# Writing out a batch loop of graph attention, with constant waits carried by the instructions

## The diff under test

The loop is written out as Python repetition, so that each of the seven turns has its own instructions; batch numbers and waited-for values become constants. The helper with the stand-alone wait and the increment of `gates` is gone: each `wait_ge` comes directly before the instruction that it belongs to, and the build attaches it there where the instruction can carry it. The arithmetic on tiles, the order of the work, the drains and the buffers are the same.

```diff
-    def __init__(self, sem, each):
-        self.sem, self.each, self.n, self.batch = sem, each, 0, None
-
-    def value(self, n=None):
-        n = self.n if n is None else n
-        return n if self.batch is None else self.batch * self.each + n
...
+    def __init__(self, sem):
+        self.sem, self.n = sem, 0
+
+
+def run_segments(run):
 
     run(PROLOGUE)
-    with eng.Fori(0, B - 1) as b:
-        enter_loop(counts, b)
+    for _ in range(B - 1):
         run(LOOP)
-        leave_loop(counts)
     run(EPILOGUE)
...
-def stand_alone_wait(eng, sem, value, gates):
-
-    eng.wait_ge(sem, value)
-    eng.sem_inc(gates, 1)
...
-            with sp.Fori(0, B - 1) as b:
-                enter_loop(counts, b)
+            for b in range(B - 1):
                 for c in range(2, NC + 2):
-                    load_chunk(x1[bass.ds(b + 1 + c // NC, 1)].rearrange("o (k p) d -> p (o k) d", p=P), c)
+                    load_chunk(x1[b + 1 + c // NC].rearrange("(k p) d -> p k d", p=P), c)
...
             def wait(count, n=None):
-                stand_alone_wait(pe, count.sem, count.value(n), gates)
+                pe.wait_ge(count.sem, count.n if n is None else n)
...
             def wait(count, n=None):
-                stand_alone_wait(dve, count.sem, count.value(n), gates)
+                dve.wait_ge(count.sem, count.n if n is None else n)
```

More of the change, by code:

```diff
@@ L681, in attention_layers @@
         px = ctx.enter_context(nc.psum_tensor("px", [P, BANK], F32))
-        gates = sem("gates")
         const_in = sem("const_in")
@@ L726, in attention_layers @@
         CONSTS = 10
-        ROWS = LOOP.blocks
-        PAIRS = LOOP.pairs
-        TASKS = LOOP.tally
         @block.sync
@@ L745, in _ @@
                 sp.dma_start(tile, src).then_inc(const_in, 16)
[L746 to L750, removed]
+            low_c = Count(low_ready)
+            read_c = Count(xn_psum)
+            done_c = Count(x_done)
+            sent_c = Count(x_out)
             def wait(count):
-                stand_alone_wait(sp, count.sem, count.value(), gates)
+                sp.wait_ge(count.sem, count.n)
             def mirror_halves(unit, g):
@@ L789, in _ @@
                         mirror_halves(unit, g)
-                dst = out[bass.ds(b, 1)].rearrange("o (k p) d -> p (o k) d", p=P)
+                dst = out[b].rearrange("(k p) d -> p k d", p=P)
                 for c in range(NC):
@@ L797, in _ @@
                 wait(sent_c)
-                sp.dma_start(xb[:], x1[bass.ds(b + 1, 1)].rearrange("o (k p) d -> p (o k) d", p=P))\
+                sp.dma_start(xb[:], x1[b + 1].rearrange("(k p) d -> p k d", p=P))\
                   .then_inc(xb_in, 16)
-                leave_loop(counts)
             dst = out[B - 1].rearrange("(k p) d -> p k d", p=P)
@@ L813, in _ @@
         def _(pool):
[L814 to L821, removed]
+            norms = Count(var_ready)
+            xb_c = Count(xb_in)
+            copied_c = Count(back_copied)
+            rc_c = Count(rc_ready)
+            sr_c = Count(sr_ready)
+            tr_c = Count(tr_ready)
+            mr_c = Count(mr_ready)
             def wait(count, n=None):
-                stand_alone_wait(pool, count.sem, count.value(n), gates)
+                pool.wait_ge(count.sem, count.n if n is None else n)
             def run_task(name, unit, c):
@@ L901, in run_segment @@
                 mr_c.n += segment.adds
-            run_segments(pool, counts, run_segment)
+            run_segments(run_segment)
         @block.tensor
         def _(pe):
[L908 to L925, removed]
+            xin_c = [Count(xin_in[c]) for c in range(2)]
+            xr_c = Count(x_ready)
+            xn_c = Count(xn_ready)
+            xt_c = Count(xt_ready)
+            zt_c = Count(zt_ready)
+            hc_c = Count(hc_ready)
+            halves_c = Count(halves_in)
+            hn_c = Count(hn_ready)
+            lr_c = Count(lr_ready)
+            sr_c = Count(sr_ready)
+            read_c = Count(scores_read)
+            exp_c = Count(exp_ready)
+            copied = {"act": Count(pt_act), "dve": Count(pt_dve)}
+            back_c = Count(back_copied)
+            ot_c = Count(ot_ready)
+            z_c = Count(z_ready)
             px_copied = [None]
             def wait(count, n=None):
-                stand_alone_wait(pe, count.sem, count.value(n), gates)
+                pe.wait_ge(count.sem, count.n if n is None else n)
             def wait_copy(row, q):
@@ L1099, in _ @@
             pe.wait_ge(slopes_set, 1)
-            run_segments(pe, counts, run_segment)
+            run_segments(run_segment)
         @block.scalar
         def _(act):
[L1105 to L1120, removed]
+            xn_c = Count(xn_psum)
+            xt_c = Count(xt_psum)
+            zt_c = Count(zt_psum)
+            proj_c = Count(proj_psum)
+            hc_c = Count(hc_ready)
+            low_c = Count(low_ready)
+            hn_c = Count(hn_psum)
+            right_c = Count(right_psum)
+            sr_c = Count(sr_ready)
+            lr_c = Count(lr_ready)
+            read_c = Count(scores_read)
+            tr_c = Count(tr_ready)
+            pv_c = Count(pv_ready)
+            back_c = Count(back_ready)
+            out_c = Count(out_done)
             def wait(count, n=None):
-                stand_alone_wait(act, count.sem, count.value(n), gates)
+                act.wait_ge(count.sem, count.n if n is None else n)
             def next_of(count):
@@ L1143, in run_task @@
                         slice((2 * c + 1) * BANK, (2 * c + 2) * BANK)
-                    if low_c.n or low_c.batch is not None:
+                    if low_c.n:
                         wait(low_c)
@@ L1243, in run_segment @@
                 out_c.n += segment.pairs
-            run_segments(act, counts, run_segment)
+            run_segments(run_segment)
         @block.vector
         def _(dve):
[L1250 to L1259, removed]
+            high_c = Count(high_ready)
+            mid_c = Count(mid_ready)
+            scores_c = Count(scores_ready)
+            lift_c = Count(lift_ready)
+            mr_c = Count(mr_ready)
+            tr_c = Count(tr_ready)
+            pv_c = Count(pv_ready)
+            out_c = Count(out_done)
+            exp_c = Count(exp_ready)
             where = [None]
             def wait(count, n=None):
-                stand_alone_wait(dve, count.sem, count.value(n), gates)
+                dve.wait_ge(count.sem, count.n if n is None else n)
             def next_of(count):
@@ L1379, in _ @@
             last.then_inc(slopes_set, 1)
-            run_segments(dve, counts, run_segment)
+            run_segments(run_segment)
 def build(nc, x, xt, adj, w0, a0, whd, bh, wod, bo, gamma, beta, w2, a2, w3, a3, out):
```

## The computation

```python
x = layernorm(x + L0(x))   # a gated sum, all batches at once
x = layernorm(x + L1(x))   # 4 heads of GAT, then a fifth GAT ("GAT2") over their outputs:
#   scores = h @ h.T; where(mask, scores, NEG); softmax; attn @ h + b; leaky_relu; layernorm
x = layernorm(x + L2(x))   # additive: e = left[:, None] + right[None, :]; leaky_relu(0.01); mask; softmax; att @ Xw
x = layernorm(x + L3(x))   # the same with leaky_relu(0.2)
```

## Baseline

| | |
|---|---|
| time, median of 3 | 5901.94 us (5892.9 to 5911.97) |
| the profiled execution | 5898.7 us, span 5896.9 us |
| mean granted TensorE clock | 0.965 |
| instructions | 163797 |
| TensorE matmul (PE) busy | 5353.8 us, 91% |
| VectorE (DVE) busy | 4219.7 us, 72% |
| ScalarE (ACT) busy | 3775.6 us, 64% |
| GpSimd (POOL) busy | 1881.5 us, 32% |
| chain that ended last | PE 72%, issue 8%, DVE 5%, ACT 4%, DVEq 4%, POOLq 2% |

### One profiled run, no edit

One profiled execution on the slowest core, in us unless ns is written; L12 is line 12 of the kernel. 1 busy time (PEld: TensorE's weight loads), 2 busy tenths in 40 slices (PEclk: granted clock), 3 DMA queues, 4 the chain that ended last, 5 costly groups with the idle time before them and its releaser, 6 DMA issues.

```text
span 5896.9 us, 163797 instructions
## 1 busy us (share of the span) xinstructions
PE 5353.8 (91%) x52610; PEld 4553.0 (77%) x52610; DVE 4219.7 (72%) x7321; ACT 3775.6 (64%) x5553; POOL 1881.5 (32%) x1724
## 2 busy tenths in 40 slices
PE   8499899989999898998989899998989989899966
PEld 7388787877788787887878777886878878787755
DVE  5666577667776778667786677767787677866766
ACT  3265567566766767666676667667576675766665
POOL 4300034042510525024250434206150152503366
PEclk9699999999999999999999999999999999999988
DMA  5200000000000000000000010000000001000000
GB/s 176 58 13 9 16 13 9 9 9 20 9 9 9 11 22 5 13 9 15 18 5 13 6 24 9 9 9 10 19 9 13 6 12 24 5 13 5 13 1 5
DMA packets 124202, 97.07 MB, mean 16 GB/s; under 512 B 94432, under 2 KB 97248, under 8 KB 123360
## 3 DMA queue, kind: packets, MB, share of 16 engines
q1 hardware_dynamic: 123360, 86.24, 5.9%
HBM read 35.35 MB, written 8.91 MB: 8 GB/s over the span
## 4 chain that ended last, share of the span: by engine, by line
PE 72%; issue 8%; DVE 5%; ACT 4%; DVEq 4%; POOLq 2%; POOL 1%; ACTq 0%; DMA 0%; SPq 0%
PE po L1059 23%; PE tp L1039 23%; PE pss L1027 10%; PE pss L1028 10%; DVEq L255 3%; ACT rows L1228 2%; POOLq L255 2%; DVE rows L1314 2%; PE px L985 2%; PE px L1047 2%; DVE pt L1326 1%; PE px L1002 1%; ACT pss L1208 1%; PE px L959 1%; PE px L969 1%
## 5 line engine op out<-in xcount | busy, mean ns | idle before, releaser
L1039 PE MATMUL tp<-ident,rows 128*128 128x128 f32 x14336 | 1992.8, 279 | 244.5 <-DVE pt L1326 193.5
L1326 DVE COPY pt<-tp 128x512 f32<-128x512 f32 x2048 | 1339.6, 686 | 957.7 <-PE tp L1039 942.3
L1228 ACT ACTIVATE rows<-rows,nm 128x2048 f32<-128x2048 f32 x896 | 1794.6, 2003 | 327.8 <-DVE nm L1314 315.3
L1039 PEld LDWEIGHTS tp<-ident,rows 128*128 128x128 f32 x14336 | 1611.8, 143 | 508.6 <-issue 457.7
L1059 PE MATMUL po<-pt,hn 128*64 128x128 f32 x28672 | 1805.4, 280 | 57.5 <-ACT ot L1189 57.3
L1059 PEld LDWEIGHTS po<-pt,hn 128*64 128x64 f32 x28672 | 1591.3, 139 | 217.3 <-issue 217.1
L1181 ACT COPY pt<-tp 128x512 f32<-128x512 f32 x1536 | 841.8, 590 | 708.9 <-PE tp L1039 702.1
L863 POOL TENSOR_TENSOR rows<-sr,mask 128x2048 f32<-128x2048 f32 x256 | 1049.2, 4101 | 154.1 <-PE tp L1039 145.9
L1027 PE MATMUL pss<-ha 128*128 128x512 f32 x2560 | 1064.5, 416 | 27.5 <-issue 13.9
L1028 PE MATMUL pss<-ha,hb 128*128 128x512 f32 x2560 | 1012.0, 395 | 0.0
L1314 DVE CUSTOM_DVE_ANT_0 rows<-pss,mask,nm 128x1024 f32<-128x1024 f32 x640 | 821.5, 1284 | 203.1 <-issue 201.2
(11 more groups left out here) (108 smaller groups left out, 3220.2 us busy)
## 6 DMA issues: line engine op xcount, KB each, us to landing
hb<-ha SPq DMA_DIRECT2D x160, 128.0 KB, 2.3
ha<-hb SPq DMA_DIRECT2D x160, 128.0 KB, 2.3
adjb<-in_adj SPq DMA_DIRECT2D x32, 512.0 KB, 5.4
xin<-x SPq DMA_DIRECT2D x34, 128.0 KB, 2.3
xb<-in_x SPq DMA_DIRECT2D x16, 256.0 KB, 2.9
x<-t SPq DMA_DIRECT2D x16, 256.0 KB, 2.4
xb<-x SPq DMA_DIRECT2D x8, 512.0 KB, 3.9
out<-xb SPq DMA_DIRECT2D x32, 128.0 KB, 3.3
```

The source lines that it names most:

```text
L1039: last = nc.tensor.transpose(tp[q % 2][:, r * P:(r + 1) * P], rows[:, row.slot, jb * P:(jb + 1) * P], ident[:])
L1228: nc.scalar.activation(rows[:, row.slot, :], rows[:, row.slot, :], ACT.Exp, scale=-1.0, bias=nm[:, row.place, 1:2], accum_out=rs[:, row.pl ...
L1326: nc.vector.tensor_copy(pt[:, CH * q:CH * (q + 1), row.k % SLOTS, :], tp[q % 2][:].rearrange("p (j n) -> p j n", n=P)).then_inc(pt_dve, 1)
```

## Timing with the edit

Run time went down by 1.7%.

The kernel after takes 5799.59 us (5796.88 to 5802.93), the kernel before on the same chip 5898.52 us: a ratio of 0.9829, 95% interval 0.9811 to 0.9848. That is 99 us, 1.7%, faster. The forecast was 5747 us.

What follows compares the result with a forecast made beforehand. TensorE was taken to bound the GAT rows and a chain of handoffs, with nothing saturated, the additive rows. Savings of 85, 65 and 5 us sum to 155, so 5902 - 155 = 5747 us, range 5640 to 5845.

Steps and rivals of the forecast that it cites:

- Handoffs in the additive rows: Additive rows, 32 a turn: four exposed waits, about 0.12 us saved in each, 110 us in seven turns, taken as 85.
- The 0.18 us that the forecast added up from VectorE's queue: VectorE's queue, one wait to the next: 0.02 + 0.07 + 0.04 + 0.05 = 0.18 us.
- 0.5 less a margin: Additive rows: 0.5 us saved a row, cut from 110 to 85 us since VectorE leaves less in the first layer.
- Saturated rows: Rows where TensorE is saturated: 0.1 us saved at weight loads in each of about 650 rows, 65 us.
- The 0.17 us ahead of weight loads: Saturated rows: weight loads stand 0.17 us behind the queue before a group of turns, part covered by running matmuls.
- Prologue and epilogue: Prologue and epilogue, before and behind the seven turns: 5 us more saved.
- The rival: TensorE: late straight code or waits holding back loads lose 67 us plus fetch stalls, 5960 us; slower by over 0.3%: 0.07.

## Afterwards

### Why the prediction was right, and which of its terms were not

**Direction and range: right.** Faster was forecast at 0.87, 5640 to 5845 us, and 5799.59 us was measured, 99 us less than before on the same chip, where 155 us were forecast. The sum has the right sign with wrong terms in it, and one that it lacked.

**The main cause.** About half of the gain is the loop and about half is the place of the waits, with their increments. With the seven turns written out with constants, but all waits still alone in the queue with their increment, the kernel took 5845.5 us against 5896.8: 51 us. In the traces these are some 20 us of branches back, 26 us in the last additive layer, where the clock differs, and some 10 us of arithmetic at most. Putting the waits on the instructions as well, where they can be carried, and dropping the increments gives the other 46 us: 16 in the first additive layer, 13 in the epilogue, 9 in head 0, 5 in GAT2, a few in the other heads, and none in the last additive layer, where by an estimate (below) the clock took back some 10 us that the waits gave. In the first additive layer it is VectorE's waits: 591.1 us with only these on the instructions, 591.3 with all engines', 607.4 with none's. In total time VectorE's alone seem to be enough (5803.1 us), but 20 of the 47 us outside the last additive layer are missing there, and a better clock in that layer (729.8 us against 744.5) makes up for them.

**Left out: the branch back.** The forecast priced a loop's waits and never looked at its end. Six times TensorE's branch took 3.56 to 3.81 us and left it idle for 2.19 to 2.48 us among rows where it is otherwise busy throughout. The three rows from there took 24.4 to 26.2 us in place of 21.9, 20 us in six. With the loop cut to two passes of three turns the stall was left only at the one branch that went back. It stood in the trace of before as 2.39 us of idle "issue" ahead of one matmul. VectorE's and GpSimd's next instruction also came 2.5 to 3.1 us behind their own branch, but TensorE works without a gap once it has started again (6.00 of 6.00 us from 1404 to 1410), so its own stall is what counts.

**Handoffs in the additive rows, forecast at 85 us: the mechanism held, the size didn't.** Between VectorE's halves the gap was 0.325 us with a register's value, 0.252 us with a constant, and 0.141 us on the instruction; from VectorE's maximum to the start of ScalarE's exponential 0.13 us became 0.04. The 0.18 us that the forecast added up from VectorE's queue is the first of these differences, register arithmetic included. So a wait costs here about what was assumed (0.12), 0.09 to 0.18 us where it is exposed. But few are: the two additive layers gave 41 us together. The first went from 606.7 to 591.3 us, 0.14 us a row, where 0.5 less a margin was assumed: VectorE is busy there 106 of 124 us, and with ScalarE's, TensorE's or GpSimd's waits alone in the queue again it took no longer (588.6 to 590.9). The last gave 25.9 us, of which some 10 are the waits and the rest the clock, by an estimate: at the same 102 us at half clock the layer took 740.2 us with all waits alone in the queue and 729.0 or 730.7 with one engine's.

**Saturated rows, forecast at 65 us: wrong.** The 0.17 us ahead of weight loads was read as the queue catching up with its waits. It is the same 0.17 us after, and heads 1 to 3 gained 4.8 us over 336 rows, 0.014 us a row. Where TensorE is busy all 70 of 70 us, its waits cost nothing: with TensorE's alone put back in the queue, heads 1 to 3 took 2022.9 us, after 2022.3. The other rows that were counted as saturated gave more, head 0 12.8 us and GAT2 some 8 besides the branch, so that all of them came to about 26 us in place of 65. A gap called "issue" that is the same 0.17 us at each place was no evidence for the price of a wait.

**Prologue and epilogue, forecast at 5 us: 13.5 measured.** The epilogue has no heads to overlap its additive rows with, so its handoffs are bare: 10.3 us in 48 rows.

**Unforecast: TensorE's clock.** TensorE's busy time fell by 41.6 us with the same 52610 matmuls. Before, the record has 414 us at 1.2 GHz, after, 349, and about half of the difference lies in the last additive layer, where TensorE pauses in each row and the clock falls and rises again and again. With the loop cut to two passes of three turns, that layer went from 770.4 to 739.5 us with its program unchanged in six of seven turns: in turn 0 the two traces agree for four rows, then a summing of 32 matmuls took 3.18 us at the lower clock in one, and the next transposes began 1.7 us later behind VectorE's half than in the other. The Trainium skill, page "TensorE: Matmul & The Clock Gate", part 1, says that the gate watches activity in a window that runs freely, so that the cost depends on where in it the matmuls fall; two stretches of the same program that drew 0.87 and 0.93 of full clock agree with that. Why before drew the long pattern in all seven turns (106 to 115 us each), with a mean clock of 0.964 to 0.968 in each execution on record, while the nine other kernels drew 729 to 745 us in sum and 0.968 to 0.973, is open. So it is also open whether these some 15 us of the gain would come again with another change.

**The rival** (straight code that comes late, or waits that hold back loads in saturated stretches, 5960 us) found nothing: no saturated stage became longer, and less was fetched for instructions (6.90 and 1.52 MB, before 7.86 and 2.97), since the loop is fetched anew in every turn too. It had the sign reversed: the loop was what stalled.

**The arithmetic** in registers is what remains of the 51 us: between the kernel with two passes of three turns and the one written out with its waits alone in the queue, ratios 0.9936 and 0.9914, lie 13 us, with one branch of 4 us in it, and the intervals overlap. So some 10 us, not shown more closely.

### What to carry to other kernels

Look at a loop's end in the trace before pricing what is in it: a branch back that leaves a saturated engine idle costs time in every turn (here 2.5 to 4.3 us), and a few turns in one pass take most of it away. Price a wait only where a drain or a late releaser exposes it, stage by stage: in the first additive layer only VectorE's counted, in the epilogue, where nothing overlaps, the others' as well. Where TensorE pauses in every row, total times of kernels that differ by one small thing can move by 10 to 15 us through its clock alone; compare the stages that don't pause, and the time at half clock in those that do, before trusting such a difference. Two edits that each seem to give the whole gain are a sign of this.

### What the runs showed of the hardware that was not expected

A branch that goes back cost TensorE 3.56 to 3.81 us, one that falls through 0.07 to 0.09. A stand-alone wait with a constant and an increment, one instruction in the trace, adds 0.11 us to a bare handoff on VectorE (0.252 for 0.141 us), a register's value another 0.07. The branch's wait goes with a fetch: a 16 KB packet of instructions starts 0.94 to 1.06 us behind it, and that queue moved a packet for 252 to 256 of TensorE's instructions whether the code was a loop or straight. Outside the last additive layer, stand-alone waits with increments cost 18, 10, 2 and -2 us for one engine each, and 47 us for all; how far that is more than the sum, from one trace each, is not shown. And one layer, with its program unchanged in six of seven turns, took 770.4 or 739.5 us, and its first rows part where the clock that TensorE was granted does.
